# Gated graph layer: sums of messages made transposed, and node transposes moved between the gate products

## What was changed

The product that sums the messages has its operands swapped: the message rows (`win`) are now stationary and `sel` moves, so the sums come out transposed. ScalarE copies bank 1 directly to `aT`; the four transposes through bank 0 and VectorE's copy (`bring_sums`) are gone. The node transposes of the next half are issued behind the three hidden-state products of this one, ahead of the wait for `aT`. ScalarE's order changes: `edge_relu` is cut in two (source rows, target rows) and moves from the first half to the end of the second, with the copy of the next iteration's transposed nodes between the two parts; `node_relu` of the next iteration's first half moves from the second half to the first, and `evacuate_h(i, 1)` stands ahead of the edge messages.

```diff
--- before.py
+++ after.py
...
@@ -1372,7 +1372,7 @@
                     (w_all[:, 4 * D:4 * D + 1], b_att.broadcast_to([P, 1])),
                     (wi, w_ihT), (wh, w_hhT), (bvec[:, 0:3], b_ih), (bvec[:, 3:6], b_hh)]
                 LAST_G = GROUPS - 1
-                summed, change = masked[:, 0, :], masked[:, 1, :]
+                change = masked[:, 1, :]
                 hd_of = [masked[:, 2 + a, :].rearrange("p (j d) -> p j d", j=J) for a in range(2)]
                 r_g, z_g, n_g, t_g = (masked[:, q, :] for q in range(4, 8))
@@ -1439,18 +1439,22 @@
                         sp.wait_ge(st[a], 16 * len(range(a, ITERS, BUFS)))
                 def act_program(act):
-                    def edge_relu(e):
+                    def edge_relu(e, q):
                         a = e.par
-                        act.wait_ge(ga[e.phase], e.lap * 32 * J + 32 * J)
+                        if q == 0:
+                            act.wait_ge(ga[e.phase], e.lap * 32 * J + 32 * J)
                         if e.at_least(2):
-                            act.wait_ge(s["etr"], e.value - 1)
+                            if q == 0:
+                                act.wait_ge(s["etr"], e.value - 1)
                             act.wait_ge(s["dot"], e.value * 2 * J - 2 * J)
-                        for out, rows in ((hs[:, a], gxw[:, e.phase]), (hd_of[a], gdw[:, e.phase])):
-                            for k in range(J):
-                                act.activation(out[:, k, :], rows[:, k, 0:D], ACT.Relu, bias=rows[:, k, D + 1:W],
-                                               scale=rows[:, k, D:D + 1]).then_inc(s["eh"], 1)
+                        out, rows = ((hs[:, a], gxw[:, e.phase]), (hd_of[a], gdw[:, e.phase]))[q]
+                        for k in range(J):
+                            act.activation(out[:, k, :], rows[:, k, 0:D], ACT.Relu, bias=rows[:, k, D + 1:W],
+                                           scale=rows[:, k, D:D + 1]).then_inc(s["eh"], 1)
                     def edge_sigmoid(e):
                         act.wait_ge(s["att"], e.value + 1)
@@ -1492,8 +1496,8 @@
                         act.wait_ge(s["agg"], g + 1)
                         if later:
-                            act.wait_ge(s["atr"], g)
-                        act.activation(summed, psum[:, 1, :], ACT.Copy).then_inc(s["base"], 1)
+                            act.wait_ge(s["sums"], g)
+                        act.activation(aT[:], psum[:, 1, :], ACT.Copy).then_inc(s["aT"], 1)
                     def gates(i, c):
                         g, later = group(i, c)
@@ -1518,33 +1522,40 @@
                     act.wait_ge(s["w"], 16 * len(weights))
                     act.wait_ge(s["bias"], 1)
-                    edge_relu(number(0))
+                    for q in range(2):
+                        edge_relu(number(0), q)
                     for e in map(number, range(LEAD)):
-                        edge_relu(e.plus(1))
+                        for q in range(2):
+                            edge_relu(e.plus(1), q)
                         edge_sigmoid(e)
                         edge_messages(e)
                     for c in range(2):
                         node_relu(number(0), c)
+                    evacuate_h(number(0), 0)
                     def body(i):
                         if i.at_least(1):
                             gates(i.plus(-1), 1)
-                        evacuate_h(i, 0)
                         evacuate_sums(i, 0)
                         if i.at_least(1):
                             candidate(i.plus(-1), 1)
-                        if has(i, LEAD + 1):
-                            edge_relu(i.plus(LEAD + 1))
+                        if has(i, 1):
+                            node_relu(i.plus(1), 0)
+                        evacuate_h(i, 1)
                         if has(i, LEAD):
                             edge_sigmoid(i.plus(LEAD))
-                        if has(i, LEAD):
                             edge_messages(i.plus(LEAD))
                         gates(i, 0)
-                        evacuate_h(i, 1)
                         evacuate_sums(i, 1)
                         candidate(i, 0)
+                        if has(i, LEAD + 1):
+                            edge_relu(i.plus(LEAD + 1), 0)
                         if has(i, 1):
-                            node_relu(i.plus(1), 0)
+                            evacuate_h(i.plus(1), 0)
+                        if has(i, LEAD + 1):
+                            edge_relu(i.plus(LEAD + 1), 1)
+                        if has(i, 1):
                             node_relu(i.plus(1), 1)
                     steps(body)(act)
                     gates(number(LAST), 1)
@@ -1584,14 +1595,6 @@
                                           w_all[:, D:2 * D].rearrange("p (o d) -> p o d", o=1)
                                           .broadcast_to([P, J, D]), ALU.add).then_inc(s["part"], 1)
-                    def bring_sums(i, c):
-                        g, later = group(i, c)
-                        dve.wait_ge(s["atr"], g + 1)
-                        if later:
-
-                            dve.wait_ge(s["sums"], g)
-                        dve.tensor_copy(aT[:], psum[:, 0, :]).then_inc(s["aT"], 1)
-
                     def candidate_input(i, c):
                         g, later = group(i, c)
@@ -1640,7 +1643,6 @@
                             candidate_input(i.plus(-1), 1)
                         if has(i, LEAD):
                             edge_dots(i.plus(LEAD))
-                        bring_sums(i, 0)
                         if has(i, LEAD):
                             add_message_bias(i.plus(LEAD))
                         if i.at_least(1):
@@ -1648,7 +1650,6 @@
                         candidate_input(i, 0)
                         if has(i, 1):
                             selections(dve, sel_made, s["agg"], i.plus(1), 0)
-                        bring_sums(i, 1)
                         update(i, 0)
                         if has(i, 1):
                             selections(dve, sel_made, s["agg"], i.plus(1), 1)
@@ -1673,8 +1674,8 @@
                                            w_all[:, 0:D], start=True, stop=True)
                         mm.then_inc(s["emm"], 1)
-                    def half(i, c):
-                        g, later = group(i, c)
+                    def node_transpose(i, c):
+                        g, _ = group(i, c)
                         if i.at_least(1):
                             pe.wait_ge(s["gate"], g * 2 - 2)
@@ -1682,10 +1683,16 @@
                             pe.wait_ge(s["nh"], i.value * NT + (c * J + k + 1))
                             mm = pe.transpose(psum[:, BANK_Z[c], k * P:(k + 1) * P], nh[:, c * J + k, :], ident[:])
                         mm.then_inc(s["ntr"], 1)
+                    def half(i, c):
+                        g, later = group(i, c)
                         ready(pe, wl, sel_made, i, c)
                         pe.wait_ge(s["part"], i.value + (LEAD + c) if has(i, LEAD - 1 + c) else ITERS)
-                        sums(pe, i, c, 1, None).then_inc(s["agg"], 1)
+                        for j in range(J):
+                            mm = pe.matmul(psum[:, 1, j * P:(j + 1) * P], win[:, i.phase, c * J + j, 0:D],
+                                           sel[:, c, j, :], start=True, stop=True)
+                        mm.then_inc(s["agg"], 1)
                         pe.wait_ge(s["nev"], g + 1)
                         h = nhT[:, c, :]
@@ -1694,17 +1701,14 @@
                             pe.wait_ge(s["t2"], g)
                         pe.matmul(psum[:, BANK_NH, :], wh[:, 2 * D:3 * D], h, start=True, stop=True)
+                        pe.matmul(psum[:, BANK_Z[c], :], wh[:, D:2 * D], h, start=True, stop=False)
                         if c == 0:
-
-                            pe.wait_ge(s["eev"], i.value + LEAD + 1 if has(i, LEAD) else ITERS)
-                        pe.wait_ge(s["base"], g + 1)
-                        for k in range(J):
-                            mm = pe.transpose(psum[:, 0, k * P:(k + 1) * P], summed[:, k * P:(k + 1) * P], ident[:])
-                        mm.then_inc(s["atr"], 1)
-                        pe.matmul(psum[:, BANK_Z[c], :], wh[:, D:2 * D], h, start=True, stop=False)
+                            node_transpose(i, 1)
+                        elif has(i, 1):
+                            node_transpose(i.plus(1), 0)
+                        pe.wait_ge(s["aT"], g + 1)
                         if c == 0 and has(i, LEAD):
                             edge_products(i.plus(LEAD))
-                        pe.wait_ge(s["aT"], g + 1)
                         pe.matmul(psum[:, BANK_R[c], :], wi[:, 0:D], aT[:], start=False, stop=True)
                         pe.matmul(psum[:, BANK_Z[c], :], wi[:, D:2 * D], aT[:], start=False, stop=True)
                         pe.matmul(psum[:, BANK_NI, :], wi[:, 2 * D:3 * D], aT[:], start=True, stop=True
@@ -1718,6 +1722,8 @@
```

(3 more changed lines are left out.)

## The computation

```python
h = jnp.maximum(_layernorm(x, axis=-1), 0.0)
xs = h[src]; xd = h[dst]
att = sigmoid(xs @ W_att[:d] + xd @ W_att[d:] + b_att)
messages = (xs @ W_msg + b_msg) * att
aggregated = segment_sum(messages, dst, num_segments=num_nodes)
gi = aggregated @ W_ih.T + b_ih
gh = h @ W_hh.T + b_hh
i_r, i_z, i_n = split(gi, 3, axis=1)
h_r, h_z, h_n = split(gh, 3, axis=1)
r = sigmoid(i_r + h_r)
z = sigmoid(i_z + h_z)
n = tanh(i_n + r * h_n)
h_new = (1.0 - z) * n + z * h
x = x + gamma * (h_new - mean(h_new, 0)) * rsqrt(var(h_new, 0) + 1e-5) + beta
```

## The kernel as it stood

| | us |
|---|---|
| median of 3 runs (2809.02 to 2815.47) | 2814.2 |
| the profiled execution's own time | 2811.14 |
| its span in the profile | 2809.7 |
| busy in the span: PE, DVE, ACT, POOL | 2182.5, 2020.3, 1736.8, 1585.3 |
| 100 us of the gated layer (2200 to 2300): busy PE, DVE, ACT, POOL | 96.40, 83.37, 81.92, 58.25 |
| granted TensorE clock there | 1.00 |

### One profiled run, no edit

The page is one execution under the profiler, slowest core; times in us unless marked ns, Lnnn a source line. Parts: engine busy times, 40 slices in busy tenths (PEclk is TensorE's granted clock), DMA queues, the critical chain, the costliest instruction groups (busy, mean ns, idle before and its releaser), DMA issues. The chain is left out here.

```text
span 2809.7 us, 58988 instructions
## 1 busy us (share of the span) xinstructions
PE 2182.5 (78%) x13734; PEld 1757.9 (63%) x13734; DVE 2020.3 (72%) x4951; ACT 1736.8 (62%) x4659; POOL 1585.3 (56%) x2172
## 2 busy tenths in 40 slices
PE   1688889889859888847676663699999999998454
PEld 0588888888849888836666662355555555554343
DVE  6567778777727777648999993488888888876332
ACT  0255555555539888837666652588888888875332
POOL 0578888888765455127777755765555555400122
PEclk9999999999969999978989885799999999999555
DMA  0456655655648888746887874445444444431998
GB/s 15 110 153 176 177 172 171 177 169 169 175 117 260 263 265 267 239 147 180 248 243 240 244 232 131 120 146 151 149 142 135 150 148 142 128 125 57 372 409 331
DMA packets 495820, 522.92 MB, mean 186 GB/s; under 512 B 56056, under 2 KB 410880, under 8 KB 495680
## 3 DMA queue, kind: packets, MB, share of 16 engines
q1 hardware_dynamic: 457264, 430.58, 47.9%
q0 software_dynamic: 38416, 90.78, 12.2%
HBM read 339.91 MB, written 181.24 MB: 185 GB/s over the span
## 5 line engine op out<-in xcount | busy, mean ns | idle before, releaser
L787 PE MATMUL psum<-wide,sel 128*128 128x128 f32 x3136 | 532.9, 288 | 28.2 <-DMA wide<-rows_later 13.8
L855 POOL DMA_INDIRECT wide<-x_w,src_at x392 | 379.8, 969 | 173.1 <-issue 83.3
L787 PEld LDWEIGHTS psum<-wide,sel 128*128 128x128 f32 x3136 | 453.1, 204 | 34.9 <-DMA wide<-rows_later 18.0
L786 PE MATMUL psum<-w_all,nhT 128*128 128x128 f32 x1568 | 316.1, 284 | 122.2 <-POOL rel L768 49.4
L765 POOL TENSOR_SCALAR sel<-ids,rel_now 128x128 f32<-128x128 f32 x588 | 346.7, 604 | 31.4 <-POOL rel_now L759 20.5
L786 PEld LDWEIGHTS psum<-w_all,nhT 128*128 128x128 f32 x1568 | 242.4, 195 | 142.0 <-ACT nhT L1007 60.7
L1397 POOL DMA_INDIRECT wide<-x_w,src_at x196 | 218.9, 1117 | 84.6 <-issue 44.8
L1163 DVE TENSOR_TENSOR wide<-psum,wide 128x512 f32<-128x512 f32 x294 | 197.9, 685 | 85.9 <-PE psum L787 81.0
L855 POOL DMA_INDIRECT wide<-in_x,src_at x196 | 190.0, 969 | 86.7 <-issue 46.4
L1397 POOL DMA_INDIRECT wide<-x_w,dst_at x196 | 198.0, 1010 | 63.5 <-issue 61.7
L391 POOL DMA_DIRECT2D out_x<-wide x49 | 43.5, 888 | 320.3 <-DVE wide L383 304.7
(11 more groups left out here) (178 smaller groups left out, 5702.3 us busy)
## 6 DMA issues: line engine op xcount, KB each, us to landing
wide<-x_w SPq DMA_DIRECT2D x196, 520.0 KB, 13.7
x_w<-wide SPq DMA_DIRECT2D x147, 520.0 KB, 3.0
wide<-rows_later SPq DMA_DIRECT2D x1176, 64.0 KB
rows_later<-wide SPq DMA_DIRECT2D x147, 256.0 KB
wide<-rows_first SPq DMA_DIRECT2D x392, 64.5 KB
wide<-in_x SPq DMA_DIRECT2D x49, 512.0 KB
newT<-wide SPq DMA_DIRECT2D x49, 512.0 KB, 3.1
wide<-newT SPq DMA_DIRECT2D x49, 512.0 KB, 11.7
```

Source lines behind the costliest of these rows:

```text
L786: pe.matmul(o, nhT[:, c, j * P:(j + 1) * P], node_w, start=True, stop=False)
L787: mm = pe.matmul(o, sel[:, c, j, :], win[:, i.phase, c * J + j, 0:D], start=node_w is None, stop=True)
L855: pool.indirect_dma_start(gx_[:, e.phase, k, :], None, x_in, bass.IndirectOffsetOnAxis(src_at[:, a, k:k + 1], 0)).then_inc(ga[a], 16)
```

## Expected

TensorE's wait for the candidate input was to bound first halves, ScalarE second halves: 16.8 us per iteration against 16.6, +9 us over 43, -3 us for the last six, about +6 us, so 2820 us, range 2796 to 2842.

## Timing with the edit

Slower: a run takes 0.97% more time than it did.

The changed kernel takes 2840.0 us (2838.17 to 2841.27) against 2814.2 us: a ratio of 1.0097, 95% interval 1.0083 to 1.0111. It is slower, by 26 us.

The account below looks back on a forecast made before the run.

Parts of the forecast that it names:

- TensorE has about 0.9 us less work per iteration: Gated layer, TensorE: four transposes of the sums per half (0.44 us) go, the node-transpose copy leaves its path; fewer waits.
- I don't expect to keep that; the transposes that filled the wait are gone or moved behind it: TensorE's candidate product must wait for the previous half's candidate input, about 2.3 us behind the reset gate's start.
- First half: 8.2 us: TensorE's chain from reset gate to next gate: 2.3 + 0.96 + 0.86 + 0.44 + 0.9 + 2.6 + 0.2, down from 8.7 us.
- In the second half ScalarE becomes the limit: 8.6 us: Tanh 2.50 us behind the gate, taking 0.63, twelve ReLUs 4.6, copy of h 0.5, waiting 0.3; up from 7.9 us.
- The last six iterations gain about 3 us: End of the gated layer: without edge ReLUs, these iterations gain about 0.5 us each, -3 us.
- The sum: Iteration 16.8 us against 16.6, +9 us over 43 iterations, -3 us for the last six: about +6 us.
- If ScalarE keeps up: 2774 us: Strongest opposite case: second half follows TensorE's chain at about 7.4 us, iteration 15.6 us; any faster outcome given 0.29.

## Review

### Why the prediction was right in its direction and too small in its size

Forecast was a slowdown of 6 us, to 2820 us with a range of 2796 to 2842, at whose upper edge it came out; the kernel takes 2840.0 us, 26 us more than before (ratio 1.0097, 1.0083 to 1.0111). The direction owes something to luck. The largest part of the loss in ScalarE's order is a stall that the forecast did not have; with that stall alone taken away the kernel took 2815.2 us, within noise of the kernel before (ratio 1.0006, 0.9997 to 1.0016). What the forecast did describe makes up for the gain, but does not by itself make the kernel slower.

**The main cause.** The change is three moves, and the kernels that add them one by one come to 2761, 2808 and 2840 us, from 2814. Swapping the operands of the sums' product, which takes the transposes of the sums and VectorE's copy away, gains 53 us. Moving the node transposes behind the hidden-state products gives back 46 us. The new order of ScalarE costs another 32 us. What the second and the third move are charged with depends on the order in which they are added, as they lie on one path. A kernel with ScalarE's new order and the node transposes ahead of TensorE's wait took 2806 us; by way of it ScalarE's order costs 45 us and the place of the transposes 34. So neither of the two is the larger for certain; together they take 79 us. The first loss is that work which used to run while TensorE had to wait in any case now stands behind the wait. In the changed kernel itself, with nothing but the node transposes put in front of the wait for the candidate input the time falls by these 34 us, and the halves without edge ReLUs fall from 7.29 to 6.85 us, by just the 0.44 us that four transposes take. The second loss is that ScalarE starts the reset gates late: 1.1 to 1.2 us behind the last product in every full half, where it was 0.20 us before. In the first half that is a copy of h put ahead of work that it holds up (25 us of the kernel), in the second half twelve ReLUs in a row.

**"TensorE has about 0.9 us less work per iteration."** Right. Eight transposes of an iteration are gone, 0.44 us for each four. With the operands swapped and all else as before, an iteration falls by more, from 16.52 to 15.43 us: 0.44 us in a first half, and 0.63 us in a second, where TensorE before also waited a little for `aT` behind the transposes. The product itself is as fast with the message rows as stationary operand: 275 ns for one matmul and 192 ns for its weight load from 1900 to 2500 us, in both kernels. That the sums come out transposed for nothing fits what the Trainium skill says (TensorE: Matmul & The Clock Gate, What a matmul computes): a matmul gives the transposed stationary operand times the moving one, so exchanging the two transposes the result. The trace agrees: the gate products take `aT` from one copy of bank 1, with no transpose between.

**"I don't expect to keep that; the transposes that filled the wait are gone or moved behind it."** Right: this is what uses up the gain. TensorE was 96% busy before and is 86% busy after; its matmuls wait 86.1 us of 600 in front of the candidate product, all for VectorE's candidate input. The wait does not come from more work on VectorE, which has less to do than before (busy 73% against 83%). It comes from the loop from the last product over reset gate, two VectorE operations and the candidate product back to the last product: what TensorE does between the wait and its last product adds to the length of the loop, and what it does ahead of the wait does not. With the update-gate product of h, 0.86 us, moved ahead of the wait, a first half fell by 0.86 us and the kernel took 2781.4 us.

**"First half: 8.2 us."** This is the step that failed: it measured 9.02 us. The terms of TensorE's chain were right (2.23 us from the gate to the candidate product, where 2.3 stood, then 0.97, 0.86, 0.43, 0.90 and 2.57). The last term, 0.2 us from the last product to the reset gate, measured 1.14 us in the iteration shown: I took it that ScalarE would be through with the edge messages in time. But the change also puts the copy of the second half's h in front of the attention sigmoid and the messages, and I did not ask what this copy waits for. It overwrites a buffer that the previous update reads, and that update stands behind the message bias in VectorE's order, so ScalarE idles 2.49 us in front of it (87.2 us in 35 iterations) and starts the reset gate 0.94 us later than the products allow. With the copy alone moved behind the messages the first half was 8.16 us, the forecast, and the kernel took 2815.2 us.

The Trainium skill says (PSUM — Partial Sum Buffer, Engine vs sequencer instructions) that the queues of ScalarE, VectorE and GpSimdE are strict first in, first out. The trace agrees for ScalarE: at 2209.9 us its four ReLUs were done, the attention sigmoid's input was complete at 2209.5 us on VectorE, and it still stood still until the copy ahead of it could run at 2212.38 us.

**"In the second half ScalarE becomes the limit: 8.6 us."** The mechanism was right, the size a little high: 8.27 us in the changed kernel. The forecast counted 0.29 us for a VectorE that is late with the previous update; in the changed kernel the late gate of the first half hides this. Once that stall was removed the second half took 8.55 us. The terms as written (2.50, 0.63, 4.6, 0.5 and 0.3) add up to 8.5 and not 8.6, as those of the first half add up to 8.3 and not 8.2; the sum of both is the same. With the copy of h behind the messages and four of the twelve ReLUs back in the first half, the second half fell to 7.56 us, which confirms that the ReLUs held it.

**"The last six iterations gain about 3 us."** Mis-sized: they gained 7.1 us (the last 11 halves). A half there takes 7.29 us against 7.89 before: 7.26 with the sums transposed alone, 7.70 with the node transposes moved as well, and 7.29 again with ScalarE's new order, in which the earlier copy of h lets the product start without waiting. No edge work is left there, so ScalarE is not late.

**The sum.** Full iterations were forecast as 8.2 + 8.6 = 16.8 us and measured 9.02 + 8.27 = 17.3 us, against 16.52 before: +34 us over 43 iterations, where 9 were forecast, and -7 for the last ones, where -3 was. The forecast compared its 16.8 with the 16.6 us of one iteration read from the trace; against the mean of 16.52 it would have been +12.

**"If ScalarE keeps up: 2774 us."** Its condition was met in one kernel, the one with the copy of h behind the messages and the edge ReLUs divided over both halves: the gates start 0.20 us behind the last product again. It took 2788 us, with an iteration of 16.0 us where 15.6 was forecast. (The 2774 us counted 40 us for the full iterations and nothing for the last ones.) By its timeline the gates then come before VectorE is free for the candidate input: the Tanh is 2.54 us behind the gate, against 2.21 in the changed kernel, and the first half takes 8.49 us where TensorE's chain was worked out as 8.2; no run tested that cause by itself. The transposed sums alone, with ScalarE's and the node transposes' old order, gave 2761 us.

### What to carry to other kernels

When the path goes round a loop through several engines, ask of each piece of work whether it stands ahead of the engine's wait or behind it. Here four transposes ahead of the wait cost nothing, and behind it up to their full 0.44 us. Before moving an instruction earlier in program order, look up every wait it carries, the one for its output buffer too, and what stands in front of the releaser in that engine's own order. A change of several moves should be timed move by move: here the first move alone was worth 53 us, and the two that came with it took 79 us.

### What the runs showed of the hardware that was not expected

Nothing new in kind. Two sizes are worth keeping: the step of four 128x128 transposes was 0.43 to 0.44 us at a granted clock of 1.00 where nothing was waited for, and the step of a 512-column product (two matmuls) 0.86 us, but 0.96 to 0.97 us when TensorE had stood still in front of it.
